# Graph network on 8 cores: the two-sided mixing of the convolutions as six products, one step late

## The diff under test

The left and right rows and the two triangles of the transposed attention matrix are each rounded to a high part (ScalarE) and given a low part by subtraction (GpSimd for the rows, VectorE for the triangles). The mixing is then six fp32r products instead of two float32 ones. It is issued one step later, behind the next graph's left projection. The transpose of the attention matrix moves to the end of the step, the transposes of h are made two graphs ahead, and the Gram matrix follows them at the end. Where the normalised rows of a later layer are made moves by one step, the value buffers shrink from 6 to 3, and the programs of the other engines are put in a matching order. Blank lines, semaphore declarations and the helpers that only got a new call are left out here.

```diff
 PROBS_BY_VECTOR = ((5, 1), (6, 0), (6, 1), (6, 2), (7, 1), (7, 2))
-VALUES = 6
+VALUES = 3
 def build(nc, x_in, adj_in, consts_in, weights_in, vectors_in, out):
...
         left, right = (odd_queries[:, k * FEATURES:(k + 1) * FEATURES] for k in (2, 3))
         own = sb("own", [128, FEATURES])
         out_squares, in_squares = (probsT[:, m].rearrange("p g n -> p (g n)")[:, 0:FEATURES] for m in range(2))
-        e_adj, attn_leftT, attn_rightT, on_diagonal = (
-            sb(name, [128, NODES]) for name in ("e_adj", "attn_leftT", "attn_rightT", "on_diagonal"))
+        left_high, left_low, right_high, right_low = (
+            sb(name, [128, FEATURES], F32R)[:, :] for name in ("left_high", "left_low", "right_high", "right_low"))
+        e_adj, on_diagonal = (sb(name, [128, NODES]) for name in ("e_adj", "on_diagonal"))
+
+        sides = sb("sides", [128, 2, NODES])
+        sides_high, sides_low = (sb(name, [128, 2, NODES], F32R) for name in ("sides_high", "sides_low"))
         neg_max, neg_max_scaled, e_sum, e_adj_sum, denom = (
             sb(name, [128, 1]) for name in ("neg_max", "neg_max_scaled", "e_sum", "e_adj_sum", "denom"))
         diag, denom_eps, o_sum, o_squares, o_mean = (
...
             if FIRST_CONV - 4 <= u < FIRST_CONV + 2 * GRAPHS - 4:
                 return u + 4
-            if FIRST_LATE - GRAPHS < u <= FIRST_LATE:
-                return u - 1
+            if FIRST_LATE - GRAPHS + 2 <= u < FIRST_LATE:
+                return u - 2
             return None
...
         def probsT_bank(a, m):
             return bank_of(a // GRAPHS, "t", a % GRAPHS, m)
+
+        def attnT_at(c):
+
+            return (headsT_bank if c < CONVS - 2 else gT_bank)[:, 0:NODES]
         def mixed_at(c):
...
             def transpose_attn(c):
                 pe.wait_ge(e_adj_done, c + 1)
-                pe.transpose(attnT_at, e_adj[:], ident).then_inc(attnT_made, 1)
+                if c > 0:
+                    pe.wait_ge(attnT_kept, c)
+                if c == CONVS - 2:
+                    pe.wait_ge(gT_rounded, CONVS)
+                pe.transpose(attnT_at(c), e_adj[:], ident).then_inc(attnT_made, 1)
             def transpose_g(c):
                 if c < 2 * GRAPHS:
...
             def gram(c):
                 pe.wait_ge(gT_kept, c + 1)
-                if c > 0:
-
-                    pe.wait_ge(attnT_kept, c)
                 for k in range(CHUNKS):
                     mm = pe.matmul(u_at, gT[:, c % 2, k], gT[:, c % 2, k], start=k == 0, stop=k == CHUNKS - 1)
                 mm.then_inc(u_made, 1)
...
                     wait_conv_done(pe, c - 2 if c < CONVS - 2 else c - 1)
                 if c == CONVS - 3:
                     wait_conv_done(pe, c - 1)
-                pe.wait_ge(attnT_kept, c + 1)
-                pe.wait_ge(left_kept, c + 1)
-                pe.matmul(mixed_at(c), attn_leftT[:], left[:], start=True, stop=False)
-                pe.wait_ge(right_kept, c + 1)
-                pe.matmul(mixed_at(c), attn_rightT[:], right[:], start=False, stop=True).then_inc(mix_made, 1)
+                for side, (high, low, split) in enumerate(((left_high, left_low, left_split),
+                                                           (right_high, right_low, right_split))):
+                    pe.wait_ge(split, c + 1)
+                    pe.wait_ge(sides_split, c + 1)
+                    pe.matmul(mixed_at(c), sides_high[:, side], high, start=side == 0, stop=False)
+                    pe.matmul(mixed_at(c), sides_high[:, side], low, start=False, stop=False)
+                    mm = pe.matmul(mixed_at(c), sides_low[:, side], high, start=False, stop=side == 1)
+                mm.then_inc(mix_made, 1)
             def project_left(c):
                 project(c, 0, left_bank, left_kept, left_made)
...
                 last, last_but_one = c + 1 == CONVS, c + 2 == CONVS
                 if c > 0:
                     project_left(c)
-                transpose_attn(c)
-                if c == 0:
+                    mix(c - 1)
+                    project_right(c)
+                    project_own(c)
+                else:
                     project_own(c)
                     project_out(GRAPHS - 1)
+                transpose_attn(c)
                 if last:
                     project_k(2, 0)
-                elif c > 0:
-                    transpose_g(c + 1)
-                if last_but_one:
+                    mix(c)
+                elif last_but_one:
                     transpose_h(2, 0)
                     transpose_h(2, 1)
-                if c > 0:
-                    project_right(c)
+                else:
+                    transpose_g(c + 2)
                 if not last:
                     gram(c + 1)
-                if c > 0:
-                    project_own(c)
-                mix(c)
                 if last:
                     project_k(2, 1)
                     project_k(2, 2)
...
             def keep_gT(c):
                 act.wait_ge(gT_made, c + 1)
+                if c > 1:
+
+                    act.wait_ge(own_made, c - 1)
                 act.copy(flat(gT[:, c % 2]), gT_bank[:, 0:FEATURES]).then_inc(gT_kept, 1)
                 act.copy(flat(gT_high[:, c % 2]), gT_bank[:, 0:FEATURES]).then_inc(gT_rounded, 1)
+
+            def round_left(c):
+                act.wait_ge(left_kept, c + 1)
+                if c > 0:
+                    act.wait_ge(mix_made, c)
+                act.copy(left_high, left).then_inc(left_rounded, 1)
+
+            def round_right(c):
+                act.wait_ge(right_kept, c + 1)
+                if c > 0:
+                    act.wait_ge(mix_made, c)
+                act.copy(right_high, right).then_inc(right_rounded, 1)
+
+            def round_sides(c):
+                act.wait_ge(attnT_kept, c + 1)
+                if c > 0:
+                    act.wait_ge(mix_made, c)
+                act.copy(flat(sides_high), flat(sides)).then_inc(sides_rounded, 1)
             def conv_exponentials(c):
                 act.wait_ge(u_max_found, c + 1)
...
                     act.activation(hs[:, c % GRAPHS], mixed_at(c), ACT.Relu).then_inc(conv_relued, 1)
             def convolution_step(u, c):
+                last = c + 1 == CONVS
+                if not last:
+                    keep_gT(c + 1)
+                square_x_in_step(u)
+                normalise_of_step(u - 1)
+                round_left(c)
                 if c > 0:
                     square_out(c - 1)
-                if c + 1 < CONVS:
-                    keep_gT(c + 1)
-                    if c + 2 == CONVS:
-                        round_hT(2, 0)
-                        round_hT(2, 1)
-                    normalise_of_step(u - 1)
-                if c + 1 == CONVS:
-                    keep_k(2, 0)
+                round_right(c)
+                if not last and u in SPLIT_IN_STEP:
+                    round_weight(SPLIT_IN_STEP[u])
                 relu_out(c - 1)
-                if c + 1 < CONVS:
+                round_sides(c)
+                if c + 2 == CONVS:
+                    round_hT(2, 0)
+                    round_hT(2, 1)
+                if not last:
                     conv_exponentials(c + 1)
                 if c + 2 == CONVS:
                     round_hT(2, 2)
                     for m in range(CHUNKS):
                         keep_q(2, m)
-                if c + 1 == CONVS:
-                    normalise_of_step(u - 1)
-                square_x(u)
-                if c + 1 < CONVS and u in SPLIT_IN_STEP:
-                    round_weight(SPLIT_IN_STEP[u])
-                if c + 1 == CONVS:
+                if last:
+                    normalise_of_step(u)
+                    square_x(LAST_NORMALISED - 1)
+                    keep_k(2, 0)
+                    normalise(LAST_NORMALISED - 1, GRAPHS - 2)
+                    square_out(c)
                     keep_k(2, 1)
                     keep_k(2, 2)
-                    square_out(c)
-                    normalise_of_step(u)
             act.dma_start(consts[:], consts_in).then_inc(consts_loaded, 16)
             for b in range(GROUP):
...
                 pool.wait_ge(o_var, c + 1)
                 pool.tensor_tensor(o_rstd[:], o_var_eps[:], minus_half[:], ALU.pow).then_inc(o_rstd_done, 1)
+            def split_left(c):
+                pool.wait_ge(left_rounded, c + 1)
+                pool.tensor_tensor(left_low, left, left_high.bitcast(F32), ALU.subtract).then_inc(left_split, 1)
+
+            def split_right(c):
+                pool.wait_ge(right_rounded, c + 1)
+                pool.tensor_tensor(right_low, right, right_high.bitcast(F32), ALU.subtract).then_inc(right_split, 1)
+
             def convolution_step(u, c):
+                if c + 1 < CONVS:
+                    split_gT(c + 1)
+                r = normalised_in_step(u)
+                squares = r is not None and by_squares(r)
+                if squares:
+                    reciprocal_deviation(r)
```

(74 more changed lines are left out.)

## What the kernel has to compute

```python
def layer(h, params):                    # the convolution; h is [graph, 128, 384]
    wl, b_l, ws, b_s, wr, b_r, g, beta = params
    u = jnp.einsum('bid,bjd->bij', h, h) / temper
    a = jax.nn.softmax(u, axis=-1)
    delta = a * adjacency_matrix
    attn = delta / (jnp.sum(delta, axis=-1, keepdims=True) + 1e-10)
    hl = h @ wl.T + b_l
    hs = h @ ws.T + b_s
    hr = h @ wr.T + b_r
    diag_a = jnp.diagonal(attn, axis1=1, axis2=2)
    ctx = jnp.einsum('bij,bjd->bid', attn * upper, hl) + diag_a[..., None] * hs + jnp.einsum('bij,bjd->bid', attn * lower, hr)
    mean = ctx.mean(-1, keepdims=True)
    var = ctx.var(-1, keepdims=True)
    o = (ctx - mean) / jnp.sqrt(var + LN_EPS) * g + beta
    return (jax.nn.relu(o), None)
```

## Baseline

| | before |
|---|---|
| time, median of 3 runs | 374.9 us (374.88 to 375.02) |
| profiled execution | 374.79 us |
| span of the slowest core | 372.7 us |
| TensorE matmul (PE) busy | 344.3 us, 92% |
| TensorE weight load (PEld) busy | 296.5 us, 80% |
| VectorE (DVE) busy | 268.5 us, 72% |
| ScalarE (ACT) busy | 217.9 us, 58% |
| GpSimd (POOL) busy | 175.6 us, 47% |
| chain that ended last | PE 76%, DVE 9%, ACT 7%, issue 3% |

### Its profile

One profiled execution on the slowest core, in us unless ns is written; L12 is line 12 of the kernel. 1 busy time (PEld: TensorE's weight loads), 2 busy tenths in 40 slices (PEclk: granted clock), 3 DMA queues, 4 the chain that ended last, 5 costly groups with the idle time before them and its releaser, 6 DMA issues.

```text
span 372.7 us, 7604 instructions; the slowest of 8 cores (371.0 to 372.7 us)
## 1 busy us (share of the span) xinstructions
PE 344.3 (92%) x2496; PEld 296.5 (80%) x2496; DVE 268.5 (72%) x1074; ACT 217.9 (58%) x722; POOL 175.6 (47%) x250
## 2 busy tenths in 40 slices
PE   2797899998999999999999999999999879999986
PEld 1586787877788998989899898889978657878864
DVE  3827686889868887777676667777735584869994
ACT  3445996998444445455574433646423388959871
POOL 2231467786723555653655433575603017426662
PEclk9999999999999999999999999999999969999999
DMA  7741016121000041040032040013002000000101
GB/s 187 205 150 66 1 32 144 62 64 38 31 0 2 1 117 54 2 128 0 2 80 92 0 128 1 1 19 89 2 0 65 1 2 1 2 22 23 45 24 63
DMA packets 13078, 18.11 MB, mean 49 GB/s; under 512 B 880, under 2 KB 13040, under 8 KB 13040
## 3 DMA queue, kind: packets, MB, share of 16 engines
q1 hardware_dynamic: 12896, 17.44, 16.6%
q10 hardware_dynamic: 144, 0.20, 0.1%
HBM read 16.06 MB, written 1.57 MB: 47 GB/s over the span
## 4 chain that ended last, share of the span: by engine, by line
PE 76%; DVE 9%; ACT 7%; issue 3%; DMA 2%; POOL 2%; SPq 0%; POOLq 0%; DVEq 0%
PE bank L337 18%; PE bank L339 17%; PE bank L338 17%; PE bank L582 5%; PE bank L597 4%; PE bank L595 4%; PE bank L471 4%; ACT probs L710 3%; DVE probs L1059 3%; PE bank L450 2%; DMA weights<-weight 2%; PE bank L485 2%; PE bank L573 2%; DVE row_abs L1069 2%; ACT probsT L719 2%
## 5 line engine op out<-in xcount | busy, mean ns | idle before, releaser
L337 PE MATMUL bank<-weights_high,odd_high 128*128 128x384 f32 x240 | 91.0, 379 | 0.0
L338 PE MATMUL bank<-weights_low,odd_high 128*128 128x384 f32 x240 | 80.4, 335 | 0.0
L710 ACT ACTIVATE probs<-probs,neg_row_max 128x128 f32<-128x128 f32 x192 | 74.8, 401 | 7.8 <-DVE row_abs L1069 7.8
L926 POOL TENSOR_TENSOR probs<-probs,inv_kept 128x512 f32<-128x512 f32 x44 | 45.6, 1063 | 60.0 <-DVE inv_kept L1077 60.0
L339 PE MATMUL bank<-weights_high,odd_high 128*128 128x384 f32 x216 | 72.6, 336 | 0.0
L337 PEld LDWEIGHTS bank<-weights_high,odd_high 128*128 128x128 f32 x240 | 45.3, 189 | 3.2 <-issue 0.2
L338 PEld LDWEIGHTS bank<-weights_low,odd_high 128*128 128x128 f32 x240 | 45.3, 189 | 3.0
L1059 DVE CUSTOM_DVE_ANT_0 probs<-adj,bank 128x128 f32<-128x128 f32 x192 | 43.5, 282 | 2.8 <-PE bank L450 2.5
L339 PEld LDWEIGHTS bank<-weights_high,odd_high 128*128 128x128 f32 x216 | 40.5, 188 | 0.0
L1176 DVE TENSOR_TENSOR qT<-bank,vectors 128x384 f32<-128x384 f32 x48 | 26.6, 555 | 18.1 <-PE bank L339 18.1
L710 ACT ACTIVATION_READ_ACCUMULATOR probs<-probs,neg_row_max 128x1 f32 x192 | 38.0, 198 | 0.0
(11 more groups left out here) (107 smaller groups left out, 829.6 us busy)
## 6 DMA issues: line engine op xcount, KB each, us to landing
weights<-weight SPq DMA_DIRECT2D x17, 576.0 KB, 5.0
vectors<-vector SPq DMA_DIRECT2D x19, 192.0 KB, 8.0
x<-x_in SPq DMA_DIRECT2D x8, 192.0 KB, 7.3
y_out<-x SPq DMA_DIRECT2D x8, 192.0 KB, 1.9
adj<-adj_in SPq DMA_DIRECT2D x2, 256.0 KB, 11.7
consts<-consts_in ACTq DMA_DIRECT2D x1, 192.0 KB, 3.5
```

The lines of the kernel that those rows point to most:

```text
L337: pe.matmul(to, left_high, right_high, start=c == 0, stop=False)
L338: pe.matmul(to, left_high, right_low, start=False, stop=False)
L710: ins = act.activation(probs[:, a % 2, h], probs[:, a % 2, h], ACT.Exp, scale=-1.0, bias=neg_row_max[:, a % 2, h:h + 1], accum_out=row_sum ...
L926: pool.tensor_tensor(probs[:, a % 2, at], probs[:, a % 2, at], inv_kept[:, a % 2, at].unsqueeze(2).to_broadcast([128, PER_CHUNK, NODES]), ...
```

## Expected

TensorE, never resting in the convolutions, was taken to bound the kernel: 374.9 us less 6.2 saved in the mixing plus 2 of waits gives 370.7, predicted as 371.0 us, range 368.0 to 376.0.

## Timing with the edit

Change in run time: +4.4%.

The changed kernel takes 391.1 us, median of 4 runs (390.85 to 391.55), against 374.9 us: ratio 1.0435, 95% interval 1.0417 to 1.0453. It is 16.2 us slower.

A forecast was written before the change was run, and what follows sets the result against it.

The forecast's parts named there:

- TensorE's saving: In the mixing, six fp32r products (1.04 us) for two float32 ones (1.30): 0.26 us saved a step, 6.2 us in 24.
- No cost of mixing one step late, or of the attention stages: All other TensorE work was to stay, and nothing was to be gained or lost in the attention stages.
- Loads of the other engines: Per 7.2 us step GpSimd 3.7 to 5.7 us, ScalarE 3.7 to 5.0, VectorE 4.8 to about 5.2; all fit 6.94.
- The ring: From mixing through deviation, scale and triangles to next mixing, about 7.0 us; TensorE waits 0.05 to 0.1 a step, some 2.
- The way to the other side: Triangles' low part late through VectorE, ScalarE, VectorE before the mixing; ring sets 7.4 us a step, 380 us; slower 0.16.
- the sum: Whole kernel: 374.9 us less 6.2 saved on TensorE plus 2 of waits, 370.7, say 371 us.
- 368.7: Time in us at which the whole kernel was to end if TensorE stays full, without added waits.

## Afterwards

### Why the prediction was wrong

The prediction was 371.0 us (368 to 376), faster with 0.77; measured were 391.1 us, 4.35% slower than before.

- **Main cause.** GpSimd's subtraction of the left rows, 1.02 us, was put into its in-order queue ahead of the deviation of the mixed rows. In steps that also normalise a graph it lengthens a ring of waits to 8.15 us (scaling, own rows, triangles, row maximum, exponentials, copy and rounding of h, split of h, deviation of the input rows, left subtraction, deviation of the mixed rows, scaling), longer than the 6.9 us that TensorE needs. Without this one subtraction the kernel took 377.9 us, without both row subtractions 376.1 us; so the two explain 15.0 of the 16.2 us and the left one alone gives back 13.3. The ring was read step by step in the middle of the convolutions; in steps 1 to 6, which took 7.4 us more than before, the subtraction left out gave back 4.3 us, and the waits there were not followed one by one.
- **TensorE's saving: right.** Six rounded products for two float32 ones were to save 0.26 us a step. Steps without waits took 6.88 to 6.96 us where 7.2 stood before, so the saving was 0.24 to 0.32 us.
- **No cost of mixing one step late, or of the attention stages: right on balance.** With the late mixing as two float32 products of unrounded parts the kernel took 374.3 us, ratio 0.9976 to before. Within it the interval before the late attention grew from 14.95 to 16.80 us, and steps 11 to 22 shrank from 7.20 to 7.11.
- **Loads of the other engines: near, and of no use.** Busy time per step was foreseen as 5.2 us on VectorE, 5.0 on ScalarE and 5.7 on GpSimd; a slow step of 8.22 us had 5.63, 4.69 and 4.87. None was full. It was wrong to infer from this that nearly all waits would vanish: averages below the step say nothing of a ring through three in-order queues.
- **The ring: the step that failed.** It was put at about 7.0 us and led through TensorE's mixing, own rows, square, deviation, scale, triangles. That path is about as long as it was put: in a step of 8.15 us the squares were ready 1.27 us before GpSimd started the deviation, and without this delay the path would take 6.9 us (an estimate, 8.15 less 1.27). It left out what stands ahead of the deviation in GpSimd's queue: the split of h, the deviation of the input rows (0.19 + 0.55 + 0.27 us busy) and the new left subtraction, and behind the triangles on ScalarE the exponentials and the copies of h. The ring that ruled was 8.15 us, and TensorE waited 16.1 us at the mixing where 2 us were expected.
- **The way to the other side** was named, with 380 us, as a late low part of the triangles by their own rounding and subtraction. The waiting instruction was the named one, but not the reason: with VectorE's subtraction of the triangles left out the kernel still took 390.8 us.
- **Not in the sum at all.** VectorE's subtraction of the triangles (0.42 us) is held up when it begins while a GpSimd subtraction runs: it then ends 0.28 us after that one. In the kernel after, 24 instances had a median of 0.43 us and a longest of 1.05. With GpSimd's deviation of the mixed rows put first in its queue the median was 1.00 us and the time 390.1 us; with that subtraction of VectorE left out as well the time was 381.3 us. So the obvious repair of the order gains only 1.0 us; by the traces it is for the most part this collision that takes the rest. Then, on the slowest core, TensorE's granted clock was 0.84 and 0.85 in two steps after waits of 1.8 and 2.8 us, which added 3.1 us of busy time; the kernel before has a stretch of 6.8 us at the lower level in its late attention.

Open in part is why 376.1 us remain, and not 368.7, without GpSimd's row subtractions. 4.6 us are waits for the low part of the triangles, six of them, four in steps 2 to 5; steps 1 to 6 took 46.6 us there and 43.8 before. The interval before the late attention is 17.0 us instead of 14.95, but it is 16.8 us with the late mixing in float32 too, so that loss comes with the new order and not with the six products. No run took the first steps apart.

### What to carry to other kernels

When an engine that sets the pace is made faster, the next bound can be, as here, no engine but a ring of waits over several in-order queues. Write down each queue's order for one step, follow one result until it comes round, and count all that stands ahead of each item; busy shares do not show it. Before work is moved to GpSimd, look also at which VectorE operations with two inputs in SBUF it will run beside, and which of the two will begin first.

### What the hardware showed

- VectorE's subtraction of two SBUF tensors (128x256) took 0.41 to 0.43 us alone and 1.25 us beside a GpSimd subtraction that had begun 0.04 us earlier. Whichever began first kept its time: in 26 instances (9 in the kernel after, 17 with the deviation first) VectorE's ended 0.28 us after the GpSimd subtraction that was running, and a GpSimd subtraction that began 0.09 us behind VectorE's took 1.21 us instead of 1.01 while VectorE's kept 0.43. Even operations on 128x1 stretched: one that takes 0.16 us took 0.64 us beside another GpSimd subtraction. VectorE's evictions of the left and right rows, which read one input from PSUM, took 0.54 to 0.56 us in all 48 instances of each kernel.
- A wait of TensorE did not always lower its clock: after 1.8 and 2.8 us it fell for part of a step in the kernel after, and with VectorE's subtraction left out a wait of 2.4 us was followed by a granted clock of 1.00.
